# Reordering the first half and splitting the down products of experts 3 to 6 in a block of attention and a mixture of experts on eight cores

## The chip, the cores and the metric

The kernel runs on the 8 cores of one Trainium2 chip. Each core computes 256 of the 2048 rows and all weights go to every core; the cores exchange nothing. The metric is the device time of the slowest core in microseconds. A core has the engines TensorE (PE in the profile; PEld is its weight load), VectorE (DVE), ScalarE (ACT), GpSimd (POOL) and SyncE (SP, which issues transfers).

## The reference

For rows of 128 features: a modulation from c, attention within groups of four rows, and eight dense experts weighted by a router. Cut to what matters:

```python
mod = silu(c) @ wmod                     # six vectors: sa, ca, ga, sb, cb, gb
ga = sign(ga) * max(|ga|, 0.25)          # gb likewise
h = layernorm(x) * (1 + ca) + sa
qk = h @ proj_qk_w.T + proj_qk_b         # then q, k by in_proj; v from proj_v likewise
o = softmax(q k^T / 4, own row masked) @ v     # 8 heads of 16, groups of 4 rows
x = x + ga * (o @ out_proj_w.T + out_proj_b)
h = layernorm(x) * (1 + cb) + sb
cw = softmax(h @ w_router) * softmax(h @ w_gating / 0.1); cw /= sum(cw)
out = sum over e of cw[e] * ((silu(h @ w_gate[e]) * (h @ w_up[e])) @ w_down[e])   # 128 -> 512 -> 128
x = x + gb * out
```

## The kernel before

Everything of a core stays in SBUF: two tiles of 128 rows (N = 256 columns once transposed). The program is written out per engine, and each engine works through its instructions in that order; semaphores tie them together. There is no scheduler.

**First half.** SP issues x, mod_a, attn_qk, attn_v, then, once attn_qk has landed, late and the eight experts. TensorE starts with matmuls on zeros (`warm`, L405 to L407, numbers in the table WARM) and has more of them at the places "mod", "k", "probs", "x1", "x2" and "h2". Then come the modulation of the first layer norm (L491, wants mod_a), the product of the qk weights (L496), transposes of the normalised rows (L501), the transposed and modulated rows hT by ACT (L348, both halves, and a copy of 64 columns for the groups' wrap), q and k (L508, L509), ga and the joint v weights (L513, L514). DVE forms key times query (`prod`, L625), TensorE sums it per head (scores, L522), DVE and ACT make the softmax, DVE weighs v (`pv`, L644), TensorE sums and transposes to oT (L551), ACT adds the value bias (L370), TensorE projects (L556). The value bias b_v comes from L526 behind the scores; the second modulation (mod_b: gb, sb, cb) from L536; POOL clamps ga and gb and makes ga_diag (L312), which out_w's product (L540) wants. POOL also raises the variance to -1/2 (`rstd_of`, L270), for both layer norms. DVE takes the statistics (L611), and after two more transposes and modulation (L379, L769) h2 is there.

**Mixture stage.** 512 hidden features of an expert are two pairs of 2 x 128; 16 pairs p in all. `up` (experts 0 to 2) does the g and u products in fp32, where each matmul is two passes of the array. `up_split` (experts 3 to 7) does three rounded matmuls for one: the weights and h2 are each a rounded part (fp32r, hi) and a rest (lo), and lo*hi + hi*hi + hi*lo is summed (`three`, L426 to L431). The rounded weights come from ACT (L332, one part of 128x512 at each pair, table HI_AT), the rests from POOL (`split_low`, L247). After g comes ACT's silu (L339), after u DVE's product act_f (`times`, L691). `down` (L473 to L483) adds act_f times the down weights, in fp32 for experts 0 to 6, three pairs late (LAG = 3), between the u products of p and the g products of p+1. Two banks each for g, u and the experts' sums e; four buffers for act_f (RING). For pairs 5 to 8 TensorE also spreads the router weights (cwB, L585), which ACT copies out. DVE adds an expert's sum, weighted, to acc (`take` L698, `add` L706). Expert 7 goes another way (its weight is put into h2w before, and `down_last`, L417, yields the output's orientation).

Of the kernel before, what the change touches and what calls it, by code (L numbers as in the profile page):

```python
# [70 lines left out]
def adaln_block(nc, xs, mod_a, attn_qk, attn_v, late, experts, out_t):  # L71
# [14 lines left out]
    GROUPS = 2 * TILES  # L86
    assert D == P and N == TILES * P

    with ExitStack() as ctx:
# [111 lines left out]
        stats_done, moments_done, var_ready, rstd_ready, xn_ready, xT_up, h_ready, h_wrapped = (  # L201
            sem("stats_done"), sem("moments_done"), sem("var_ready"), sem("rstd_ready"), sem("xn_ready"), sem("xT_up"), sem("h_ready"), sem("h_wrapped"))
        q_up, k_up, q_done, prod_done, scores_up, arg_ready, exp_done, probs_ready, v_up = (
            sem("q_up"), sem("k_up"), sem("q_done"), sem("prod_done"), sem("scores_up"), sem("arg_ready"), sem("exp_done"), sem("probs_ready"), sem("v_up"))
        pv_done, oT_up, oT_ready, proj_up, x1_ready, centred, x2_by_act, x2_by_dve, x2T_up, h2_by_act, h2_by_dve = (
            sem("pv_done"), sem("oT_up"), sem("oT_ready"), sem("proj_up"), sem("x1_ready"), sem("centred"), sem("x2_by_act"), sem("x2_by_dve"),
# [8 lines left out]
            sem("g_up"), sem("u_up"), sem("silu_done"), sem("act_done"), sem("down_up"), sem("last_up"))  # L215
        part_done, acc_done, out_done = sem("part_done"), sem("acc_done"), sem("out_done")
# [49 lines left out]
        def _(pool):  # L266
# [13 lines left out]
            def gate(i):  # L280
# [39 lines left out]
            for i in range(2 * (E - FIRST_SPLIT)):  # L320
                split_low(pool, i)

        @block.scalar
        def _(act):
            parts = [0]

            def split_to(end):

                for i in range(parts[0], end):
                    e, m = divmod(i, 2)  # L330
                    act.wait_ge(w_in[e + FIRST_SPLIT], 16)
# [21 lines left out]
            act.wait_ge(ga_up, 1)  # L353
# [50 lines left out]
        def _(pe):  # L404
# [28 lines left out]
            def up_split(p):  # L433
# [3 lines left out]
                if p % PAIRS_E == 0:  # L437
                    pe.wait_ge(w_lo_done, 2 * (e - FIRST_SPLIT) + 1)
# [406 lines left out]
```

## Time and profile before

| | us |
|---|---|
| three timed runs | 67.09, 68.19, 68.30; median 68.19 |
| the profiled execution | 67.47 |
| its span on the slowest core (core 2) | 65.3; the other cores 63.8 to 64.8 |
| PE busy (matmuls) | 60.3, 92% of the span |
| PEld, DVE, ACT, POOL busy | 54.6, 31.2, 25.7, 21.9 |
| first product of the mixture stage starts | 21.31 |
| last matmul ends, output transfer starts | 62.95 |
| share of PE in the chain that ended last | 81% |

Matmuls overlap in the array, so a group's mean duration is longer than the distance from one start to the next. The chain of waits gives that distance: it follows the work that ended last, and each row has its start, its share of the chain's time, and engine, tile and line. In the groups of instructions the idle time stands behind the busy time, with the engine that ended it.

### The profile page before, as it was taken

How to read it: one execution, taken by the hardware profiler on the slowest of the kernel's cores; microseconds unless marked ns; L12 is line 12 of the kernel's file. 1: busy time of each engine (PE TensorE's matmuls, PEld its weight loads, DVE VectorE, ACT ScalarE, POOL GpSimd, SP SyncE). 2: the span in 40 equal slices, each digit the busy share in tenths (PEclk: the TensorE clock that was granted, in tenths of full speed). 3: DMA queues.
4: the chain of work that ended last, by engine and by line, in shares of the span. 5: the costliest groups of instructions: out<-in, count | busy, mean ns of one | idle time of the engine just before them, and what ended most of it. 6: DMA issues, size and time to landing. Idle time of an engine off the chain costs nothing.

```text
span 65.3 us, 1078 instructions; the slowest of 8 cores (63.8 to 65.3 us)
## 1 busy us (share of the span) xinstructions
PE 60.3 (92%) x378; PEld 54.6 (84%) x378; DVE 31.2 (48%) x93; ACT 25.7 (39%) x52; POOL 21.9 (33%) x40
## 2 busy tenths in 40 slices
PE   3979978999998999999999999999999999999950
PEld 3959957999795888888878898989999999999940
DVE  1057217381164188786046424540890953548540
ACT  5210164290435248660097365666463123303000
POOL 4437924606031000006999926436720000000000
PEclk9999999999999999999999999999999999999999
DMA  0934999998999999950000000000000000000002
GB/s 0 189 75 140 188 185 245 260 354 222 290 346 352 309 339 380 342 219 4 0 0 10 0 0 0 0 0 5 0 0 0 0 0 10 0 0 0 0 0 80
DMA packets 2165, 7.42 MB, mean 114 GB/s; under 512 B 240, under 2 KB 1008, under 8 KB 2160
## 3 DMA queue, kind: packets, MB, share of 16 engines
q1 hardware_dynamic: 2016, 7.29, 37.9%
q10 hardware_dynamic: 144, 0.07, 0.4%
q8 instruction: 3, 0.05, 0.3%
q14 instruction: 2, 0.02, 0.1%
HBM read 7.22 MB, written 0.13 MB: 113 GB/s over the span
## 4 chain that ended last, share of the span: by engine, by line
PE 81%; DMA 5%; ACT 3%; DVE 3%; issue 1%; POOL 1%; SPq 1%; DVEq 0%; ACTq 0%
PE e L424 20%; PE g L424 8%; PE u L424 8%; DMA mod_a_sb<-mod_a 5%; PE g L430 4%; PE g L429 4%; PE u L430 4%; PE u L431 4%; PE u L429 4%; PE g L431 4%; PE m L407 3%; PE m L417 3%; PE m L585 3%; PE m L522 2%; PE g L551 2%; PE g L491 2%
## 5 line engine op out<-in xcount | busy, mean ns | idle before, releaser
L247 POOL TENSOR_TENSOR w_lo<-w_raw,w_hi 128x512 fp32r<-128x512 f32 x10 | 12.8, 1301 | 15.1 <-DVE h_lo L791 10.1
L691 DVE TENSOR_TENSOR act_f<-silu_g,u 128x512 f32<-128x512 f32 x16 | 11.0, 686 | 14.4 <-PE u L431 10.4
L339 ACT ACTIVATE silu_g<-g 128x512 f32<-128x512 f32 x16 | 9.5, 594 | 14.5 <-PE g L431 11.3
L424 PE MATMUL e<-act_f,w_raw 128*128 128x256 f32 x56 | 14.6, 386 | 0.0
L424 PEld LDWEIGHTS e<-act_f,w_raw 128*128 128x128 f32 x56 | 9.8, 189 | 1.4
L407 PE MATMUL m<-idle 128*128 128x128 f32 x42 | 7.9, 347 | 1.1 <-DVE idle L716 1.1
L407 PEld LDWEIGHTS m<-idle 128*128 128x128 f32 x42 | 7.2, 258 | 1.1 <-DVE idle L716 1.1
L429 PE MATMUL g<-h_hi,w_lo 128*128 128x256 f32 x20 | 7.5, 373 | 0.0
L424 PE MATMUL g<-h,w_raw 128*128 128x256 f32 x24 | 6.3, 383 | 0.2 <-ACT h L379 0.2
L424 PE MATMUL u<-h,w_raw 128*128 128x256 f32 x24 | 6.2, 382 | 0.0
L332 ACT ACTIVATE w_hi<-w_raw 128x512 fp32r<-128x512 f32 x10 | 6.2, 621 | 0.0
L430 PE MATMUL g<-h_hi,w_hi 128*128 128x256 f32 x20 | 5.6, 279 | 0.0
L431 PE MATMUL g<-h_lo,w_hi 128*128 128x256 f32 x20 | 5.6, 278 | 0.0
L424 PEld LDWEIGHTS g<-h,w_raw 128*128 128x128 f32 x24 | 4.4, 190 | 0.9 <-ACT h L379 0.4
L424 PEld LDWEIGHTS u<-h,w_raw 128*128 128x128 f32 x24 | 4.5, 190 | 0.6
L698 DVE SCALAR_TENSOR_TENSOR part<-e,gates,cwB 128x256 f32<-128x256 f32 x7 | 3.4, 480 | 2.5 <-PE e L424 2.2
L430 PE MATMUL u<-h_hi,w_hi 128*128 128x256 f32 x16 | 4.5, 279 | 0.0
L429 PE MATMUL u<-h_hi,w_lo 128*128 128x256 f32 x16 | 4.5, 278 | 0.0
L431 PE MATMUL u<-h_lo,w_hi 128*128 128x256 f32 x16 | 4.5, 278 | 0.0
L429 PEld LDWEIGHTS g<-h_hi,w_lo 128*128 128x128 f32 x20 | 3.8, 189 | 0.3
L430 PEld LDWEIGHTS g<-h_hi,w_hi 128*128 128x128 f32 x20 | 3.8, 189 | 0.3
L431 PEld LDWEIGHTS g<-h_lo,w_hi 128*128 128x128 f32 x20 | 3.8, 188 | 0.0
(153 smaller groups left out, 89.8 us busy)
## 6 DMA issues: line engine op xcount, KB each, us to landing
w_raw<-experts SPq DMA_DIRECT2D x8, 768.0 KB, 14.6
late_sb<-late SPq DMA_DIRECT2D x1, 264.0 KB, 3.5
attn_qk_sb<-attn_qk SPq DMA_DIRECT2D x1, 192.0 KB, 3.9
attn_v_sb<-attn_v SPq DMA_DIRECT2D x1, 192.0 KB, 3.9
x<-xs SPq DMA_DIRECT2D x1, 132.0 KB, 2.5
mod_a_sb<-mod_a SPq DMA_DIRECT2D x1, 128.0 KB, 3.6
out_t<-acc SPq DMA_DIRECT2D x1, 64.0 KB, 1.6
out_t<-acc ACTq DMA_DIRECT2D x1, 64.0 KB, 1.6
```

The costliest lines, as they stand in the source:

```text
L247: eng.tensor_tensor(w_lo[:, e, m, :], w_raw[:, e + FIRST_SPLIT, m, :], w_hi[:, e, m, :].bitcast(F32), ALU.subtract).then_inc(w_lo_done, 1)
L332: act.activation(w_hi[:, e, m, :], w_raw[:, e + FIRST_SPLIT, m, :], ACT.Copy).then_inc(w_hi_done, 1)
L339: act.activation(silu_g[:, p % 2, :], g_ps[p % 2][:, :], ACT.Silu).then_inc(silu_done, 1)
L407: pe.matmul(bank[:, 0:P], idle[:, :], idle[:, :], start=True, stop=True)
L417: last = pe.matmul(last_ps[t], w_raw[:, E - 1, 2, tile(first + c)], act_f[:, p % RING, c * N + t * P:c * N + (t + 1) * P], start=p == IN_P ...
L424: return pe.matmul(out, w_raw[:, e, m, tile(chunk)], moving, start=first, stop=end)
L429: pe.matmul(out, w_lo[:, e - FIRST_SPLIT, m, tile(chunk)], hi[:, :], start=True, stop=False)
L430: pe.matmul(out, w_hi[:, e - FIRST_SPLIT, m, tile(chunk)], hi[:, :], start=False, stop=False)
L431: return pe.matmul(out, w_hi[:, e - FIRST_SPLIT, m, tile(chunk)], lo[:, :], start=False, stop=True)
L585: last = pe.matmul(m_ps[(i + 1) % 2][:, c * N:(c + 1) * N], pick_r[:, 2 * i + c, :], cwT[:, :], start=True, stop=True)
L691: dve.tensor_tensor(act_f[:, p % RING, :], silu_g[:, p % 2, :], u_ps[p % 2][:, :], ALU.mult).then_inc(act_done, 1)
L698: dve.scalar_tensor_tensor(out=part[:, e % 2, :], in0=e_ps[e % 2][:, 0:N], scalar=gates[:, GB:GB + 1], in1=cwB[:, e, :], op0=ALU.mult, op1 ...
```

## The change

The table and the code of the first half are put in another order, and eight down products take another form:

- SP issues attn_qk ahead of mod_a, and attn_v waits for attn_qk to have landed.
- WARM: 8 matmuls at the start for 7, 1 at "mod" for 3, 1 at "x1" for 4, and those at "probs" are gone.
- The second half of hT and of oT is made by DVE (the first stays with ACT), each with a semaphore of its own.
- The value-bias product moves from behind the scores to between ga and the joint v weights; ACT's copy of ga waits for it (same bank).
- mod_b's three products move from behind v to behind proj, ACT's copy of them behind x1, and POOL's second rstd ahead of the work on them.
- POOL's memset of pick moves ahead of the first rstd.
- For experts 3 to 6 the down weights are split like the others (14 parts in w_hi and w_lo for 10, HI_AT longer). For pairs 6 to 13 ACT rounds act_f to act_hi (`high`), DVE forms act_lo (`low`), and TensorE runs three rounded matmuls per chunk (`down_split`).

```diff
-HI_AT = {0: 1, 1: 2, 2: 3, 3: 4, 4: 5, 5: 6, 6: 7, 7: 8, 8: 9, 9: 10}
-WARM = {"start": 7, "mod": 3, "k": 1, "probs": 3, "x1": 4, "x2": 3, "h2": 2}
+HI_AT = {0: 1, 1: 2, 2: 3, 3: 5, 4: 6, 5: 7, 6: 8, 7: 9, 8: 10, 9: 11, 10: 13, 11: 14}
+WARM = {"start": 8, "mod": 1, "k": 1, "x1": 1, "x2": 3, "h2": 2}
...
+    SPLITS = [(e, m) for e in range(FIRST_SPLIT, E) for m in range(3 if e < E - 1 else 2)]
+    SPLIT_PAIR = FIRST_SPLIT * PAIRS_E
...
             sp.dma_start(x[:, :], xs).then_inc(x_in, 16)
+            sp.dma_start(attn_qk_sb[:, :], attn_qk).then_inc(attn_qk_in, 16)
             sp.dma_start(mod_a_sb[:, :], mod_a).then_inc(mod_a_in, 16)
-            sp.dma_start(attn_qk_sb[:, :], attn_qk).then_inc(attn_qk_in, 16)
+            sp.wait_ge(attn_qk_in, 16)
             sp.dma_start(attn_v_sb[:, :], attn_v).then_inc(attn_v_in, 16)
-            sp.wait_ge(attn_qk_in, 16)
...
+            def high(p):
+                act.wait_ge(act_done, p + 1)
+                if p >= RING:
+                    act.wait_ge(down_up, p + 1 - RING)
+                act.activation(act_hi[:, p % RING, :], act_f[:, p % RING, :], ACT.Copy).then_inc(hi_done, 1)
...
             for p in range(PAIRS):
+                if SPLIT_PAIR < p <= IN_PARTS:
+                    high(p - 1)
...
+            def down_split(p):
+                e, first = p // PAIRS_E, 2 * (p % PAIRS_E)
+                if p % PAIRS_E == 0:
+                    pe.wait_ge(part_done, e - 1)
+                    pe.wait_ge(w_lo_done, 3 * (e - FIRST_SPLIT) + 3)
+                pe.wait_ge(lo_done, p + 1 - SPLIT_PAIR)
+                for c in range(2):
+                    n = slice(c * N, (c + 1) * N)
+                    last = three(e_ps[e % 2][:, 0:N], e, 2, first + c, (act_hi[:, p % RING, n], act_lo[:, p % RING, n]),
+                                 p % PAIRS_E == 0 and c == 0, p % PAIRS_E == PAIRS_E - 1 and c == 1)
+                last.then_inc(down_up, 1)
...
-                if 0 <= p - LAG < IN_PARTS:
+                if 0 <= p - LAG < SPLIT_PAIR:
                     down(p - LAG)
+                elif SPLIT_PAIR <= p - LAG < IN_PARTS:
+                    down_split(p - LAG)
...
+            def low(p):
+
+                dve.wait_ge(hi_done, p + 1 - SPLIT_PAIR)
+                dve.tensor_tensor(act_lo[:, p % RING, :], act_f[:, p % RING, :], act_hi[:, p % RING, :].bitcast(F32), ALU.subtract).then_inc(lo_done, 1)
...
+            dve.wait_ge(mod_a_ready, 1)
+            dve.wait_ge(xT_up, 2)
+            dve.tensor_scalar(hT[:, tile(1)], xT_ps[1][:, 0:P], mods[:, CA:CA + 1], mods[:, SA:SA + 1], ALU.mult, ALU.add).then_inc(h_by_dve, 1)
...
+            dve.wait_ge(b_v_ready, 1)
+            dve.wait_ge(oT_up, 2)
+            dve.tensor_scalar(oT[:, tile(1)], oT_ps[1][:, 0:P], b_v[:, :], None, ALU.add).then_inc(oT_by_dve, 1)
...
                 times(p)
+                if SPLIT_PAIR < p <= IN_PARTS:
+                    low(p - 1)
```

TensorE between the scores and the mod_b products, before (m, g, u, e are PSUM banks; L531 is v, L536 mod_b, L540 out_w, L542 and L543 proj's x and bias, L551 oT, L556 proj):

```order
L526 MATMUL g<-x,attn_v_sb 128x128 [waits ga_raw]
L531 MATMUL m<-a_qkv,hT 128x128 [waits h_wrapped,bias_ready,a_v_ready]
L531 MATMUL m<-a_qkv,hT 128x128 x3
L536 MATMUL u<-c_silu,late_sb 128x128 [waits late_in]
L536 MATMUL u<-c_silu,late_sb 128x128 x2
L540 MATMUL u<-ga_diag,late_sb 128x128 [waits gate_ready]
L542 MATMUL e<-x,ident 128x128
L543 MATMUL e<-ga_diag,out_b_rep 128x128
L542 MATMUL e<-x,ident 128x128
L543 MATMUL e<-ga_diag,out_b_rep 128x128
L407 MATMUL m<-idle 128x128 [waits arg_ready]
L407 MATMUL m<-idle 128x128 x2
```

The same place now, from behind v on (L562 out_w, L571 oT, L576 proj, L580 mod_b):

```order
L562 MATMUL u<-ga_diag,late_sb 128x128 [waits late_in,gate_ready]
L564 MATMUL e<-x,ident 128x128
L565 MATMUL e<-ga_diag,out_b_rep 128x128
L564 MATMUL e<-x,ident 128x128
L565 MATMUL e<-ga_diag,out_b_rep 128x128
L571 MATMUL g<-ident,pv 128x128 [waits pv_done,b_v_ready]
L571 MATMUL g<-ident,pv 128x128 x2
L571 MATMUL g<-ident,pv 128x128 [waits pv_done]
L571 MATMUL g<-ident,pv 128x128 x2
L576 MATMUL e<-out_wT,oT 128x128 [waits oT_by_act,out_w_ready]
L576 MATMUL e<-out_wT,oT 128x128 [waits oT_by_dve]
L580 MATMUL u<-c_silu,late_sb 128x128 [waits arg_ready]
```

The bias product, mod_b and the warming matmuls are gone from between the scores and oT; mod_b stands behind proj.

ACT over pairs 8 and 9 before:

```order
L339 ACTIVATE silu_g<-g0 128x512 [waits act_done,g_up]
L389 ACTIVATE cwB<-m0 128x512 [waits cwB_up]
L332 ACTIVATE w_hi<-w_raw 128x512 [waits w_in7]
L339 ACTIVATE silu_g<-g1 128x512 [waits act_done,g_up]
L332 ACTIVATE w_hi<-w_raw 128x512 [waits w_in7]
```

and now:

```order
L344 ACTIVATE act_hi<-act_f 128x512 [waits down_up,act_done]
L350 ACTIVATE silu_g<-g0 128x512 [waits act_done,g_up]
L401 ACTIVATE cwB<-m0 128x512 [waits cwB_up]
L337 ACTIVATE w_hi<-w_raw 128x512 [waits w_in6]
L344 ACTIVATE act_hi<-act_f 128x512 [waits down_up,act_done]
L350 ACTIVATE silu_g<-g1 128x512 [waits act_done,g_up]
L337 ACTIVATE w_hi<-w_raw 128x512 [waits w_in6]
```

The copy act_hi of the pair before stands ahead of each silu, and waits for act_f of that pair.

DVE over pairs 8 and 9 now (before, the rows are the same without those of act_lo):

```order
L717 TENSOR_TENSOR act_f<-silu_g,u0 128x512 [waits down_up,silu_done,u_up]
L722 TENSOR_TENSOR act_lo<-act_f,act_hi 128x512 [waits hi_done]
L717 TENSOR_TENSOR act_f<-silu_g,u1 128x512 [waits down_up,silu_done,u_up]
L722 TENSOR_TENSOR act_lo<-act_f,act_hi 128x512 [waits hi_done]
L729 SCALAR_TENSOR_TENSOR part<-e0,gates,cwB 128x256 [waits gb_ready,cwB_ready,down_up]
L737 TENSOR_TENSOR acc<-acc,part 128x256 [waits acc_done,part_done]
L836 TENSOR_TENSOR h2w<-h2,cwB 128x256 [waits h2_by_dve,h2_by_act,cwB_ready]
```

act_lo of pair 7 and 8 stands behind act_f of pair 8 and 9, ahead of part and acc.

## Rows read from the trace of the kernel before

**Rows 1.** The page: TensorE's granted clock in 40 slices, and its busy time.

```profile
PE 60.3 (92%) x378; PEld 54.6 (84%) x378; DVE 31.2 (48%) x93; ACT 25.7 (39%) x52; POOL 21.9 (33%) x40
...
PEclk9999999999999999999999999999999999999999
```

**Rows 2.** The chain of waits in order of time, the start: start us, us, what.

```profile
1.21 3.58 DMA mod_a_sb<-mod_a
...
7.32 0.43 PE u L496 x2
...
7.99 0.79 ACT hT L348 x2
8.83 0.71 PE e L508 x2
```

**Rows 3.** Timeline, L491 on core 2, then on core 1: start us, us, engine, line.

```profile
4.92 1.20 PE L491 MATMUL g<-c_silu,mod_a_sb 128*128 128x128 f32 x4 [0.46 <-DMA mod_a_sb<-mod_a]
...
4.59 0.71 PE L491 MATMUL g<-c_silu,mod_a_sb 128*128 128x128 f32 x4
```

**Rows 4.** The page's DMA issues: KB, us from issue to landing.

```profile
attn_qk_sb<-attn_qk SPq DMA_DIRECT2D x1, 192.0 KB, 3.9
```

**Rows 5.** The chain of waits, from the scores to oT.

```profile
12.35 0.26 PE g L526 x2
...
13.51 0.67 PE u L536 x6
...
15.30 0.67 PE m L407 x6
15.97 1.35 PE g L551 x12
17.34 0.38 ACT oT L370
```

**Rows 6.** Timeline of DVE and POOL in the first half.

```profile
7.79 0.42 DVE L735 COPY a_qkv<-u 128x256 f32<-128x256 f32 x1 [1.48 <-PE u L496]
...
13.92 1.02 DVE L644 TENSOR_TENSOR pv<-m,probs 128x384 f32<-128x384 f32 x2
...
20.73 0.41 DVE L769 TENSOR_SCALAR h<-m,cb_one,raw_mods 128x128 f32<-128x128 f32 x1 [0.52 <-PE g L568]
...
12.31 0.40 POOL L312 TENSOR_TENSOR ga_diag<-ident,gates 128x128 f32<-128x128 f32 x1
```

**Rows 7.** The chain of waits, two pairs of the mixture stage.

```profile
46.80 0.12 PE g L429
...
48.22 0.86 PE e L424 x4
...
55.81 0.12 PE g L429
...
57.17 0.86 PE e L424 x4
```

**Rows 8.** The page's groups: busy us, mean ns of one, idle before.

```profile
L247 POOL TENSOR_TENSOR w_lo<-w_raw,w_hi 128x512 fp32r<-128x512 f32 x10 | 12.8, 1301 | 15.1 <-DVE h_lo L791 10.1
L691 DVE TENSOR_TENSOR act_f<-silu_g,u 128x512 f32<-128x512 f32 x16 | 11.0, 686 | 14.4 <-PE u L431 10.4
L339 ACT ACTIVATE silu_g<-g 128x512 f32<-128x512 f32 x16 | 9.5, 594 | 14.5 <-PE g L431 11.3
...
L332 ACT ACTIVATE w_hi<-w_raw 128x512 fp32r<-128x512 f32 x10 | 6.2, 621 | 0.0
...
L698 DVE SCALAR_TENSOR_TENSOR part<-e,gates,cwB 128x256 f32<-128x256 f32 x7 | 3.4, 480 | 2.5 <-PE e L424 2.2
```

**Rows 9.** Timeline of POOL and DVE about 47 us; acc's durations min/median/max.

```profile
46.46 1.28 POOL L247 TENSOR_TENSOR w_lo<-w_raw,w_hi 128x512 fp32r<-128x512 f32 x1 [0.47 <-ACT w_hi L332]
...
47.09 0.94 DVE L706 TENSOR_TENSOR acc<-acc,part 128x256 f32<-128x256 f32 x1
...
L706 DVE TENSOR_TENSOR acc<-acc,part x7: 420/425/935, 36.0 to 61.7; 128x256 f32<-128x256 f32 x7
```

More of the change, by code:

```diff
@@ L169, in adaln_block @@
         silu_g = sb("silu_g", [P, 2, 2 * N])
+        act_hi = sb("act_hi", [P, RING, 2 * N], F32R)
+        act_lo = sb("act_lo", [P, RING, 2 * N], F32R)
         act_f = sb("act_f", [P, RING, 2 * N])
@@ L243, in split_low @@
         def split_low(eng, i):
-            e, m = divmod(i, 2)
+            e, m = SPLITS[i]
             eng.wait_ge(w_hi_done, i + 1)
-            eng.tensor_tensor(w_lo[:, e, m, :], w_raw[:, e + FIRST_SPLIT, m, :], w_hi[:, e, m, :].bitcast(F32), ALU.subtract).then_inc(w_lo_done, 1)
+            eng.tensor_tensor(w_lo[:, e - FIRST_SPLIT, m, :], w_raw[:, e, m, :], w_hi[:, e - FIRST_SPLIT, m, :].bitcast(F32), ALU.subtract).then_inc(w_lo_done, 1)
         block = ctx.enter_context(nc.Block())
@@ L299, in _ @@
                                pattern=[[HD, HEADS], [0, SPREAD]], channel_multiplier=-1).then_inc(head_set, 1)
+            then(pool.memset(pick[:, :, :], 0.0))
             rstd_of(0)
-            then(pool.memset(pick[:, :, :], 0.0))
             pool.wait_ge(xn_ready, TILES)
@@ L365, in _ @@
             act.wait_ge(b_v_ready, 1)
-            act.wait_ge(mod_b_up, 1)
-            act.activation(raw_mods[:, GB:CB + 1], mod_b_ps[:, 0:3 * P:P], ACT.Copy).then_inc(mod_b_raw, 1)
-            for t in range(TILES):
-                act.wait_ge(oT_up, t + 1)
-                act.activation(oT[:, tile(t)], oT_ps[t][:, 0:P], ACT.Identity, bias=b_v[:, :]).then_inc(oT_ready, 1)
+            act.wait_ge(oT_up, 1)
+            act.activation(oT[:, tile(0)], oT_ps[0][:, 0:P], ACT.Identity, bias=b_v[:, :]).then_inc(oT_by_act, 1)
             for t in range(TILES):
@@ L424, in exact, with three @@
                 return pe.matmul(out, w_raw[:, e, m, tile(chunk)], moving, start=first, stop=end)
-            def three(out, e, m, chunk, moving):
+            def three(out, e, m, chunk, moving, first=True, end=True):
                 hi, lo = moving
-                pe.matmul(out, w_lo[:, e - FIRST_SPLIT, m, tile(chunk)], hi[:, :], start=True, stop=False)
-                pe.matmul(out, w_hi[:, e - FIRST_SPLIT, m, tile(chunk)], hi[:, :], start=False, stop=False)
-                return pe.matmul(out, w_hi[:, e - FIRST_SPLIT, m, tile(chunk)], lo[:, :], start=False, stop=True)
+                pe.matmul(out, w_lo[:, e - FIRST_SPLIT, m, tile(chunk)], hi, start=first, stop=False)
+                pe.matmul(out, w_hi[:, e - FIRST_SPLIT, m, tile(chunk)], hi, start=False, stop=False)
+                return pe.matmul(out, w_hi[:, e - FIRST_SPLIT, m, tile(chunk)], lo, start=False, stop=end)
             def up_split(p):
@@ L504, in _ @@
             last.then_inc(bias_up, 1)
-            pe.wait_ge(h_ready, TILES)
+            pe.wait_ge(h_by_act, 1)
+            pe.wait_ge(h_by_dve, 1)
             pe.wait_ge(a_qk_ready, 1)
@@ L532, in _ @@
             last.then_inc(v_up, 1)
+            pe.wait_ge(gate_ready, 1)
             pe.wait_ge(late_in, 16)
-            for slot, i in enumerate((GB, SB, CB)):
-                last = pe.matmul(wide(mod_b_ps, slot), late_w[i], c_silu[:, :].to_broadcast([P, P]), start=True, stop=True)
-            last.then_inc(mod_b_up, 1)
-            pe.wait_ge(gate_ready, 1)
             pe.matmul(out_w_ps[:, 0:D], out_w, ga_diag[:, :], start=True, stop=True).then_inc(out_w_up, 1)
@@ L554, in _ @@
             for t in range(TILES):
-                pe.wait_ge(oT_ready, t + 1)
+                pe.wait_ge((oT_by_act, oT_by_dve)[t], 1)
                 pe.matmul(proj_ps[t][:, 0:D], oT[:, tile(t)], out_wT[:, :], start=False, stop=True).then_inc(proj_up, 1)
+            pe.wait_ge(arg_ready, 1)
+            for slot, i in enumerate((GB, SB, CB)):
+                last = pe.matmul(wide(mod_b_ps, slot), late_w[i], c_silu[:, :].to_broadcast([P, P]), start=True, stop=True)
+            last.then_inc(mod_b_up, 1)
             warm(WARM["x1"], score_ps)
```

46 lines of the change are left out of this document (23 added, 23 removed).

## The prediction

> **What bounds the kernel now.** I read the page's busy shares first: TensorE (PE) is busy 92% of the span of 65.3 us, and no other engine that computes as much as half of it [rows 1]. So the question is which TensorE work goes away, and whether what replaces it on the other engines keeps up. Next the chain of waits in order of time, since the change touches three stretches of it. From 4.79 to 8.83 us the chain runs from the landing of mod_a over two modulation products, three warming matmuls, the qk product and the transposes to hT on ACT [rows 2]. From 12.35 to 17.32 it is TensorE in a row, without a gap, until the attention output oT; only then come short hand-overs to ACT and VectorE (DVE) [rows 5]. From 21.3 to 62.9 it is TensorE alone: the 16 pairs of the mixture stage. There a pair without the cwB products is 12 rounded matmuls and then 4 passes of an unrounded down product (an fp32 matmul runs as two passes) [rows 7].
>
> **Baseline of the sum.** The profiled execution took 67.47 us for its 65.3 us span. The three timed runs have a median of 68.19 (67.09 to 68.3), 0.7 above it.
>
> **Down products of experts 3 to 6.** Eight down pairs (6 to 13) go from 4 unrounded passes to 6 rounded matmuls. The unrounded four take 0.86 us [rows 7]. The rounded ones are read from the g and u products of the same shape: 46.80 to 48.22 is twelve in 1.42 us, 0.118 each; 55.81 to 57.17 is twelve in 1.36, 0.113 each [rows 7]. Six are 0.71 or 0.68, so a pair gains 0.15 to 0.18 us; three of the eight lie in the slower stretch, five in the quicker one. Sum 1.35 us, bounds 1.2 and 1.45. The Trainium skill (TensorE: Matmul & The Clock Gate, Back-to-back issue gap) gives about 109 ns for 256 columns; an estimate from it would be 8 x (0.86 - 0.65) = 1.7 us. The rows show more per matmul than that, and I keep to them.
>
> **What this asks of the others.** Each of the eight pairs adds an ACT copy act_hi and a DVE subtract act_lo of 128x512; eight is also the number of their waits. The nearest rows: ACT's w_hi copy of that shape 0.621 us, DVE's act_f of that shape 0.686 [rows 8]. act_f reads one operand from PSUM, act_lo both from SBUF, so I take 0.69 and bound the wait below. POOL and ACT get four more weight parts each (14 for 10) at 1.301 and 0.621 [rows 8]. The new TensorE period from pair 9 on is 1.41 + 0.71 = 2.12 us, later 2.04. ACT per pair: silu 0.594 + act_hi 0.621 + one part 0.621 = 1.84 (one pair has two parts and the h2w copy, and is over); POOL 1.30; DVE act_f + act_lo = 1.38, plus in every second pair part and acc, 0.48 + 0.43 [rows 8, 9], so 1.83 on average. All fit, none by much. Two things are new in the order. ACT does act_hi of the pair before ahead of silu, so a ring closes that TensorE isn't in: act_f, act_hi, silu, act_f. It costs 0.686 + 0.621 + 0.594 = 1.90 us at most, under 2.04. And TensorE's down product waits for act_lo; that has two pairs of lead: act_lo of pair p follows act_f of p+1, the down product follows the u products of p+3. The weights are early: the last part of now is made at 46.46 and wanted after 55.81 [rows 7, 9], and the four more, at one or two per pair, still come pairs ahead. How far may act_f slip before TensorE feels it? It is wanted by the u products of p+2, which start two down products, two g products and one u product, 3.5 us, behind the end of those of p; less act_f itself that leaves 2.8 us. Price of all this on the path: nothing, upper bound 0.6 us near the end, where act_lo of pair 13 has only some 0.3 us of lead.
>
> **Between scores and oT.** TensorE loses the value-bias product here (0.26), the three mod_b products (0.67) and three warming matmuls (0.67) [rows 5]. Gone from this place are 1.60 us. Behind them stands pv: DVE starts it at 13.92 and its two halves end at 14.94, about 14.43 for the first [rows 6]. TensorE, left with v (from 12.61 to 13.51, 0.90) and the out_w and proj group (14.18 to 15.30, 1.12), would be free at 12.35 + 0.90 + 1.12 = 14.37. So oT starts at 14.5, not 15.97, and ends at 15.85, not 17.32: 1.47 us. What is next late is pv, 0.1 us away. The other condition is ga_diag on POOL, ready at 12.71 [rows 6]; its chain starts about 0.25 later, as raw_mods now waits for the bias product too, and out_w wants it at 13.24. The value-bias product moves to before the scores, where TensorE waits for prod anyway, so it costs from 0 to its own 0.26; 0.03, as I see about 0.2 of waiting there. The second half of oT goes to DVE: a DVE copy of this shape with a scalar takes 0.41 (h), ACT's oT 0.38 [rows 5, 6]; it also stands ahead of the first statistics. Bounds -0.1 and +0.1, taken as 0. mod_b fills the place of three of the four warming matmuls behind proj, so that place is as long as before. On POOL the second rstd now comes before mod_b's gate work and no longer can wait for it; on ACT raw_mods stands after x1, where ACT would otherwise wait for rstd. Sum of the stretch 1.45, bounds 1.25 and 1.5.
>
> **hT on two engines.** ACT now does the first half only and DVE the second, after its a_qkv copy of 0.42 at 7.79 [rows 6]: 8.14 + 0.41 = 8.55, product at 8.6 instead of 8.83 [rows 2]. Gain 0.2; bounds 0, if the two halves still come one after the other, and 0.4, half of hT's 0.79.
>
> **The start.** The mod_a transfer goes behind attn_qk, which is larger. On this core mod_a lands at 4.79 [rows 2], attn_qk at 1.68 + 3.9 = 5.6 with attn_v behind it [rows 4]. Now mod_a is third and attn_v waits: I put it between these, 5.3, 0.5 later. Against it stand two warming matmuls less, 0.8 us at the pace of this stretch (six passes from 6.12, where L491 ends, to 7.32), 0.45 at the full one (0.67 for six) [rows 2, 3, 5]. One more warming matmul at the head ends near 4.95, before mod_a. The clock: the granted clock reads nine tenths or more all along [rows 1], yet the four passes of L491 take 1.20 here and 0.71 on core 1 [rows 3], so on this core they run at the lower of TensorE's two levels, 1.2 and 2.4 GHz, and the time of the rise differs between cores. Since the slowest core counts, and this one was slow for that reason, I take a gain of 0.2, bounds -0.7 and +0.8. attn_v, now issued at about 5.2, is wanted at 9.3; POOL's pick memset ahead of rstd runs while the input is on its way. Both 0.
>
> **Sum.** 1.35 + 1.45 + 0.2 + 0.2 = 3.2 us. From the profiled execution 64.3; from the median 65.0. I say **64.6**.
>
> **Rivals.**
>
> *Late clock.* With TensorE idle from 4.95 to 5.3 and again before q, the level could rise some 3 us later than now. For: this core has an idle slot of 0.46 before L491 and runs it at half pace, core 1 has none and runs it at nearly full pace [rows 3]. Against: at 7.32 this core's qk product does its two passes of 256 columns in 0.43, as fast as the e passes later [rows 2, 7]. The work up to the k product, about 2.2 us at the full level, would take twice that, of which 0.6 is in the sum: +1.6, so 66.2. Chance 10%.
>
> *DVE and POOL in each other's way, and slower.* The trace has it: acc started at 47.09, in the midst of w_lo (46.46, 1.28 us), and took 0.94 instead of 0.43; it ended 0.3 after w_lo [rows 9]. The Trainium skill (SBUF — State Buffer, Who interferes with whom) says that a DVE tensor_tensor with both inputs in SBUF contends with a GpSimd instruction that reads SBUF, and whoever starts first keeps the other out. By that rule, the trace agrees. In this change ACT hands POOL its part just before DVE reaches act_lo, in step, so act_lo of pairs 8 to 11 can lose up to 1.2 us each. Worked out: over two pairs DVE has 2 x 1.38 + 0.91 = 3.7 us of its own against TensorE's 4.3; w of waiting at each of the three SBUF-only instructions makes 3.7 + 3w. Over the three double pairs with POOL at work the slip is 3 x (3w - 0.6), less 2.8 of lead. With the 0.5 us of the row it is 2.7, all within the lead: no loss. At w = 1.3, a whole w_lo each time, it is 9.9 - 2.8 = 7.1 us, 71.5 in the end, slower than before. It turns at w = 0.86, where 3.2 us are eaten. For: the pattern is in step. Against: when acc meets POOL's idle time it waits for nothing, and each waiting op shifts the next out of step. Chance 5%.
>
> *The ring sets the pace.* Hand-overs of 0.05 to 0.1 us in act_f, act_hi, silu bring 1.90 to 2.1 or more; with act_lo in DVE's way to 2.3. Over eight pairs at 0.25 each 2 us, minus what the lead hides: about 65.8. Chance 8%.
>
> **Numbers.** Forecast 77%, with its own range 63.5 to 65.8 (the bounds of the start and of the median against the profiled run). The range for 8 in 10 takes in most of the late-clock and ring cases: **63.4 to 66.2**. Two per cent of 68.19 is 1.36 us, about what a measurement of this kernel can tell from no change; faster means under 66.8. Chances: faster 0.87, within 2% 0.08, slower 0.05.
>
> **What would show it.** In the chain after: g and u products of pairs 10 to 13 followed by six e products of 0.11 to 0.12 each, no wait for act_lo or silu; period 2.1. oT products to start within 0.2 us of the first pv's end, without warming matmuls ahead. The chain from the last oT product to the first g product as long as now (5.3 us from 15.97). The q product 0.6 us after the transposes. In DVE's rows act_lo 0.69, or up to 1.9 where it meets w_lo. Wrong would be: TensorE idle slots in the mixture stage released by act_lo, silu or act_f; L491 after 5.8; matmuls of 128x128 at 420 ns after 8 us; out_w waiting for gate_ready.

## The result, and the profile after

The changed kernel takes 70.05 us (median of 4 runs, 69.79 to 70.93) against 67.85 (4 runs, 67.09 to 68.30) for the kernel before: ratio 1.0415, 95% interval 1.0369 to 1.0461. It is slower by 2.2 us where 3.2 us of gain were forecast. Here and below a median is of all executions, and a ratio leaves out those in which one die ran at a lower clock and over 1% longer, or which took over 1.5% more than the fastest of their kernel. The profiled execution took 69.79 us, with a span of 67.7 us.

The page of the changed kernel: busy time, two lines of busy tenths, the granted clock, then groups of instructions.

```profile
PE 59.7 (88%) x380; PEld 54.0 (80%) x380; DVE 40.9 (60%) x103; ACT 31.3 (46%) x62; POOL 27.2 (40%) x44
...
PE   3984999998989999999999999999995968993950
...
PEclk9999999999999999999999999999999999999999
...
L252 POOL TENSOR_TENSOR w_lo<-w_raw,w_hi 128x512 fp32r<-128x512 f32 x14 | 18.0, 1311 | 15.8 <-DVE h_lo L830 8.7
L717 DVE TENSOR_TENSOR act_f<-silu_g,u 128x512 f32<-128x512 f32 x16 | 10.9, 684 | 9.6 <-PE u L443 5.6
L722 DVE TENSOR_TENSOR act_lo<-act_f,act_hi 128x512 fp32r<-128x512 f32 x8 | 7.6, 947 | 0.0
L344 ACT ACTIVATE act_hi<-act_f 128x512 fp32r<-128x512 f32 x8 | 5.0, 629 | 3.9 <-DVE act_f L717 3.9
L737 DVE TENSOR_TENSOR acc<-acc,part 128x256 f32<-128x256 f32 x7 | 5.2, 738 | 0.2
```

PE fell from 92% to 88% of the span [rows 1], and its line has holes in the last quarter. act_lo was to take 0.69 us and takes 0.947 on average; acc, which read 420, 425 and 935 ns [rows 9], has a mean of 738 ns. The operations of the same engines that stand in the same queues, act_f (684) and act_hi (629), take what they should.

The first product of the mixture stage and DVE's last addition, on the slowest core (0): start, duration.

```profile
21.25 1.13 PE L436 MATMUL g<-h,w_raw 128*128 128x256 f32 x4 [0.16 <-ACT h L389]
...
64.96 0.73 DVE L744 SCALAR_TENSOR_TENSOR acc<-m,gates,acc 128x128 f32<-128x128 f32 x2 [0.46 <-PE m L429]
```

I call the distance between the starts of these two the length of the mixture stage: 43.71 us here; on core 2 of the kernel before it is 41.26, and all eight cores of either kernel agree with theirs within 0.05. So 2.45 us were lost in the stage, and on the slowest core the first half gained nothing: its first product starts at 21.25, before at 21.31. What TensorE waits for from 34 us on (total, times, longest):

```profile
PE e L441 <- DVE act_lo L722: 1.1, 1, 1.1
...
PE e L441 <- DVE part L729: 0.8, 1, 0.8
...
PE u L441 <- DVE act_f L717: 0.7, 1, 0.7
```

Before, there is no such wait. DVE, then POOL, then ACT about the first two of these waits (core 0, timeline):

```profile
45.92 0.69 DVE L717 TENSOR_TENSOR act_f<-silu_g,u 128x512 f32<-128x512 f32 x1 [1.41 <-PE u L443]
46.52 1.73 DVE L722 TENSOR_TENSOR act_lo<-act_f,act_hi 128x512 fp32r<-128x512 f32 x1
48.17 0.47 DVE L729 SCALAR_TENSOR_TENSOR part<-e,gates,cwB 128x256 f32<-128x256 f32 x1
48.68 1.42 DVE L737 TENSOR_TENSOR acc<-acc,part 128x256 f32<-128x256 f32 x1
50.02 1.51 DVE L836 TENSOR_TENSOR h2w<-h,cwB 128x256 f32<-128x256 f32 x1
51.45 0.67 DVE L717 TENSOR_TENSOR act_f<-silu_g,u 128x512 f32<-128x512 f32 x1
52.05 0.68 DVE L722 TENSOR_TENSOR act_lo<-act_f,act_hi 128x512 fp32r<-128x512 f32 x1
53.37 0.69 DVE L717 TENSOR_TENSOR act_f<-silu_g,u 128x512 f32<-128x512 f32 x1 [0.64 <-PE u L443]
53.97 1.75 DVE L722 TENSOR_TENSOR act_lo<-act_f,act_hi 128x512 fp32r<-128x512 f32 x1
55.65 0.47 DVE L729 SCALAR_TENSOR_TENSOR part<-e,gates,cwB 128x256 f32<-128x256 f32 x1
```

```profile
46.40 1.30 POOL L252 TENSOR_TENSOR w_lo<-w_raw,w_hi 128x512 fp32r<-128x512 f32 x1 [0.47 <-ACT w_hi L337]
48.52 2.73 POOL L252 TENSOR_TENSOR w_lo<-w_raw,w_hi 128x512 fp32r<-128x512 f32 x2 [0.82 <-ACT w_hi L337]
53.87 1.30 POOL L252 TENSOR_TENSOR w_lo<-w_raw,w_hi 128x512 fp32r<-128x512 f32 x1 [2.63 <-ACT w_hi L337]
```

```profile
45.21 0.60 ACT L350 ACTIVATE silu_g<-g 128x512 f32<-128x512 f32 x1
45.70 0.62 ACT L337 ACTIVATE w_hi<-w_raw 128x512 fp32r<-128x512 f32 x1
...
52.70 0.58 ACT L350 ACTIVATE silu_g<-g 128x512 f32<-128x512 f32 x1
53.17 0.62 ACT L337 ACTIVATE w_hi<-w_raw 128x512 fp32r<-128x512 f32 x1
```

Read them side by side. w_lo starts at 46.40 and ends at 47.70; act_lo, begun 0.12 behind it, takes 1.73. At 52.05 POOL is idle, and act_lo takes 0.68. At 53.97 it is again 0.10 behind a w_lo, and takes 1.75. acc and h2w meet the two parts of 48.52 to 51.25 and take 1.42 and 1.51 for some 0.42.

Two chains run side by side: silu, act_f, act_lo on DVE and silu, w_hi, w_lo on ACT and POOL. (act_f also wants its u product; at 45.92 that ended last, 0.07 behind the silu, at 53.37 the silu did.) act_f and w_hi differ by 0.07 us, so both times POOL comes first by 0.1.

act_f of pair 10 starts at 51.45, 3.6 us behind the place where its u product gives way to the next (47.84), and the u product of pair 12, which could start at 51.37, waits for it until 52.27; part, and with it the e product that waits for it, come late in the same way: that product starts at 56.17, about 1.0 late.

The third wait, of the last split e product for act_lo, meets nothing on POOL, whose last part ended at 55.18. There the lateness is passed on. act_f at 53.37 had its u product, which its row names, since 50.12, and waited for the silu of 52.70 to 53.28; that silu stood behind act_hi (52.16), and act_hi waited for the act_f of 51.45. So act_f to act_f took 1.92 us, with DVE idle for 0.64 of it, and the same happens from 56.83 to 58.75.

The start (timeline of TensorE, core 0, then core 7): modulation, warming, qk product, transposes, q.

```profile
5.99 1.19 PE L515 MATMUL g<-c_silu,mod_a_sb 128*128 128x128 f32 x4 [1.10 <-DMA mod_a_sb<-mod_a]
6.98 0.63 PE L419 MATMUL m<-idle 128*128 128x128 f32 x2
7.40 1.06 PE L520 MATMUL u<-attn_qk_sb 128*128 128x256 f32 x2
...
9.54 0.73 PE L533 MATMUL e<-hT,a_qkv 128*128 128x256 f32 x1
```

```profile
5.79 0.68 PE L515 MATMUL g<-c_silu,mod_a_sb 128*128 128x128 f32 x4 [0.90 <-DMA mod_a_sb<-mod_a]
6.31 0.39 PE L419 MATMUL m<-idle 128*128 128x128 f32 x2
6.53 0.60 PE L520 MATMUL u<-attn_qk_sb 128*128 128x256 f32 x2
...
8.01 0.67 PE L533 MATMUL e<-hT,a_qkv 128*128 128x256 f32 x2 [0.22 <-DVE hT L769]
```

mod_a now lands at 5.9 us on core 0 (issued at 1.69, 4.2 on its way; before 4.79 [rows 2]). TensorE has waited 1.10 us by then, and cores 0, 2 and 6 run the next 3.5 us at half pace (1.06 against 0.60 for the same two matmuls). q comes 3.5 us behind the modulation there, 2.2 on cores 3, 4, 5 and 7, 2.7 on core 1. From q on, the first half is shorter as meant: q to first g product 11.44 us on six cores (11.71 and 11.83 on cores 0 and 2, whose slower pace reaches beyond q), before 12.48. On core 0 that is 0.77 us gained behind q against 0.71 lost up to it. On core 7, TensorE and DVE at the attention output:

```profile
13.78 1.58 PE L571 MATMUL g<-ident,pv 128*128 128x128 f32 x12 [0.20 <-DVE pv L670]
15.29 1.06 PE L576 MATMUL e<-out_wT,oT 128*128 128x128 f32 x4
```

```profile
13.07 1.02 DVE L670 TENSOR_TENSOR pv<-m,probs 128x384 f32<-128x384 f32 x2
```

The warming matmuls ahead of oT are gone, and TensorE waits 0.20 us for pv in their place.

### The profile page after: what moved, and what is told of

Its sections match the earlier page's. It is cut to its first block and busy times, and to the rows that moved or that the text cites. A ratio compares the mean times of both kernels' runs of the same rounds, so it can differ in the third digit from the quotient of the medians.

```text
span 67.7 us, 1118 instructions; the slowest of 8 cores (64.5 to 67.7 us)
## 1 busy us (share of the span) xinstructions
PE 59.7 (88%) x380; PEld 54.0 (80%) x380; DVE 40.9 (60%) x103; ACT 31.3 (46%) x62; POOL 27.2 (40%) x44
## 5 line engine op out<-in xcount | busy, mean ns | idle before, releaser
L252 POOL TENSOR_TENSOR w_lo<-w_raw,w_hi 128x512 fp32r<-128x512 f32 x14 | 18.0, 1311 | 15.8 <-DVE h_lo L830 8.7
L337 ACT ACTIVATE w_hi<-w_raw 128x512 fp32r<-128x512 f32 x14 | 8.5, 621 | 0.0
L722 DVE TENSOR_TENSOR act_lo<-act_f,act_hi 128x512 fp32r<-128x512 f32 x8 | 7.6, 947 | 0.0
L344 ACT ACTIVATE act_hi<-act_f 128x512 fp32r<-128x512 f32 x8 | 5.0, 629 | 3.9 <-DVE act_f L717 3.9
L436 PE MATMUL e<-act_f,w_raw 128*128 128x256 f32 x24 | 6.6, 396 | 0.0
L441 PE MATMUL e<-act_hi,w_lo 128*128 128x256 f32 x16 | 4.7, 295 | 1.9 <-DVE act_lo L722 1.1
L737 DVE TENSOR_TENSOR acc<-acc,part 128x256 f32<-128x256 f32 x7 | 5.2, 738 | 0.2
L436 PEld LDWEIGHTS e<-act_f,w_raw 128*128 128x128 f32 x24 | 4.2, 189 | 1.0
L441 PEld LDWEIGHTS e<-act_hi,w_lo 128*128 128x128 f32 x16 | 3.0, 187 | 2.3 <-DVE act_lo L722 1.3
L443 PE MATMUL e<-act_lo,w_hi 128*128 128x256 f32 x16 | 4.5, 280 | 0.0
```

Of the source, the lines that this page charges most:

```text
L252: eng.tensor_tensor(w_lo[:, e - FIRST_SPLIT, m, :], w_raw[:, e, m, :], w_hi[:, e - FIRST_SPLIT, m, :].bitcast(F32), ALU.subtract).then_inc ...
L337: act.activation(w_hi[:, e - FIRST_SPLIT, m, :], w_raw[:, e, m, :], ACT.Copy).then_inc(w_hi_done, 1)
L344: act.activation(act_hi[:, p % RING, :], act_f[:, p % RING, :], ACT.Copy).then_inc(hi_done, 1)
L436: return pe.matmul(out, w_raw[:, e, m, tile(chunk)], moving, start=first, stop=end)
L441: pe.matmul(out, w_lo[:, e - FIRST_SPLIT, m, tile(chunk)], hi, start=first, stop=False)
L443: return pe.matmul(out, w_hi[:, e - FIRST_SPLIT, m, tile(chunk)], lo, start=False, stop=end)
```

## Experiments

"Stage" is the length of the mixture stage as above; "q to g" is the time from the q product to the stage. Each group of runs had one chip.

**First group: the change taken apart.** e1 has the new first half and the down products of before:

```diff
-    SPLITS = [(e, m) for e in range(FIRST_SPLIT, E) for m in range(3 if e < E - 1 else 2)]
+    SPLITS = [(e, m) for e in range(FIRST_SPLIT, E) for m in range(3 if 3 <= e < 3 else 2)]
+    SPLIT_END = 3 * PAIRS_E
```

(the new condition never holds, so every expert has two rounded parts and no down product is split), and HI_AT of before. e2 has the first half of before and the new down products. e3 is the changed kernel with one line of POOL replaced:

```diff
-eng.tensor_tensor(w_lo[...], w_raw[...], w_hi[...].bitcast(F32), ALU.subtract)
+eng.memset(w_lo[...].bitcast(F32), 0.0)
```

e4 is the changed kernel with the transfer order of before.

> The new first half with the mixture stage of before (no down product split). Theory (the loss is in the mixture stage: the subtractions on VectorE wait for GpSimd's): the stretch from the first g product to the last matmul is 41.6 us as before, so the time is that of before give or take 0.6, since the first half gains about 1.1 us behind the q product and gives it back at the start on the slowest core (mod_a lands up to 1.1 us later). Rival (the first half is what costs): slower than before by 1 us or more.

> The first half of before with the down products of experts 3 to 6 split. Theory: mixture stage 44.1 us against 41.6, time 70.3, about 2.4 above before; act_lo up to 1.75 us where it meets w_lo. Rival (the split costs only together with the earlier start of the new first half, for instance through late expert weights): within 1 us of before.

> The changed kernel with GpSimd's subtractions replaced by writes of zeros to w_lo, of the same size and with the same waits: GpSimd reads nothing from SBUF there (this leaves out the rests of the weights). Theory (the lock between the two engines): every act_lo takes 0.69, acc 0.43, and of the 3.1 us of TensorE's waits in the mixture stage at most 0.5 is left; mixture stage 41.0, time about 3 us under the changed kernel's 70.05, so 67. Rival (VectorE's own load or the ring act_f, act_hi, silu is too long): the waits of TensorE stay at 2 us or more and the time at 69 or above.

> The changed kernel with the transfers in the order of before (mod_a, attn_qk, attn_v, then the wait). Theory (the order makes mod_a land later): L515 starts between 4.7 and 5.0 on all cores instead of 4.4 to 6.0, so the slowest core gains 0.8 us: 69.2. Rival (the landing times scatter whatever the order): no change, 70.0.

| | us, median | ratio to before | q to g | stage | TensorE waits in it |
|---|---|---|---|---|---|
| e1 | 66.45 | 0.981 (0.974 to 0.988) | 11.44 | 41.26 | 0 |
| e2 | 71.37 | 1.040 (1.026 to 1.053) | 12.48 | 43.70 | 2.6 |
| e3 | 65.83 | 0.972 (0.958 to 0.985) | 11.44 | 40.21 | 0 |
| e4 | 68.57 | none | 11.44 | 43.71 | 2.6 |

(e4 has no ratio.) The executions that the ratios use are 65.70 and 66.00 for e1, 69.38 and 70.12 for e2, 64.83 and 65.56 for e3, and 66.96 to 67.20 for the kernel before; e4 has 67.80 and 68.12 of that kind. The two halves of the change have opposite signs: the first half alone is 1.9% faster (interval 1.2 to 2.6%, so not surely by 2%), the split alone 4.0% slower (2.6 to 5.3%), with the same three waits. e1, e3 and e4 all came out faster than I had expected (67.1 give or take 0.6, 67 and 69.2 us). e3 does everything but read on POOL:

```profile
L252 POOL MEMSET w_lo<- 128x512 f32 x14 | 7.1, 525 | 22.9 <-ACT w_hi L337 14.2
...
L722 DVE TENSOR_TENSOR act_lo<-act_f,act_hi 128x512 fp32r<-128x512 f32 x8 | 5.5, 685 | 0.0
```

act_lo is at 685 ns in all eight, the waits are gone, and the stage is 1.05 us under before and 3.50 under the changed kernel. DVE's added load is the same in e3, so it isn't the load. A memset is also shorter (0.53 for 1.31), but the two still run at the same time, and act_lo doesn't lengthen. On core 0, DVE and POOL:

```profile
44.76 0.69 DVE L722 TENSOR_TENSOR act_lo<-act_f,act_hi 128x512 fp32r<-128x512 f32 x1
...
44.62 0.53 POOL L252 MEMSET w_lo<- 128x512 f32 x1 [1.24 <-ACT w_hi L337]
```

Three of the eight act_lo of every core overlap a memset so, and take 0.683 to 0.690; the other five take 0.682 to 0.687. In the changed kernel two of eight overlap a subtraction and take 1.72 to 1.75.

e4 has the modulation at 4.67 to 4.97 (changed kernel: 4.40 to 6.04) and q at 8.09 at the latest (9.56). But e1 and e3, which have the new transfer order on the same chip, start the modulation at 5.07 to 5.55 and have q at 8.48 at the latest: like with like, the order is worth some 0.4 us of q.

**Second group: who has to move.** e5 is e4 with the parts rounded earlier:

```diff
-HI_AT = {0: 1, 1: 2, 2: 3, 3: 5, 4: 6, 5: 7, 6: 8, 7: 9, 8: 10, 9: 11, 10: 13, 11: 14}
+HI_AT = {0: 1, 1: 2, 2: 3, 3: 8, 4: 9, 5: 10, 6: 12, 7: 13, 8: 14}
```

e6 splits the down products of experts 5 and 6 only (four pairs, 12 parts, rounded at pairs 0 to 8), with mod_a first. e7 is the changed kernel with

```diff
-dve.tensor_tensor(act_lo[...], act_f[...], act_hi[...].bitcast(F32), ALU.subtract)
+dve.memset(act_lo[...].bitcast(F32), 0.0)
```

and e8 is e1 with mod_a first and WARM "start" 7.

> The changed kernel with the transfer order of before (mod_a ahead of attn_qk), and ACT rounds the weight parts of the later experts two to three pairs sooner (HI_AT), so that POOL's 14 subtractions follow each other and end near 48 us of the span for near 55. No work is added or removed. Theory (POOL's reading subtraction holds VectorE up where the two meet, and the tail has no slack for it): act_lo of pairs 11 to 13 come back to 0.69 us, TensorE's waits in the mixture stage are 0.5 us or less in sum for 2.6, and the stretch from the first mixture product to the last acc is 40.3 to 41.0 us for 43.71; the time is 65.6 to 66.4 us beside the 68.57 us of the same kernel with the late parts. Rival (VectorE simply has too much to do behind pair 10, whoever else is at work): the waits stay at 2 us or more and the time at 68 us or more. Third possibility: the meetings only move to the earlier pairs, where the three matmuls of a down product wait in the same way: waits of 1 to 2 us, now between 40 and 48 us of the span.

> Only the down products of experts 5 and 6 (pairs 10 to 13) are split, experts 3 and 4 stay unrounded; 12 parts for 14, and the last is rounded at pair 12; transfer order of before. Theory: each split down product is worth 0.16 us of TensorE, so four are worth 0.6 us; POOL ends its parts near 50 us, ahead of most of the added work on VectorE, and at most one meeting is left (0 to 0.5 us): first mixture product to last acc 40.6 to 41.2 us. Rival (load of VectorE at the tail): the added work stands just where the last waits were, so the stretch is 42 us or more, as long as a kernel that splits eight.

> The changed kernel, in which VectorE's subtraction for act_lo is replaced by a memset of the same 128x512 tile, which reads nothing; left out is the rest of the activations. POOL's subtractions stay. Theory (two engines that both read and write SBUF alone hold each other up): act_lo no longer meets w_lo, so the waits on act_lo and part go; acc and h2w still meet it (1.4 to 1.5 us each near 49 to 51 us), so the wait on act_f may stay in part: TensorE's waits 0 to 1.0 us for 2.6, first mixture product to last acc 40.4 to 41.8 us for 43.7. Rival (acc and h2w alone are what makes VectorE late): the waits keep 1.5 us or more.

> The first half of the change alone, with the down products of before, the transfer order of before and 7 warming matmuls at the start for 8. Theory: the modulation product starts at 4.3 to 4.9 us (before 4.25 to 4.92), the stretch from q to the first mixture product is 11.44 us as in the run of the first half with the new transfer order, and the time is 0.5 to 1.0 us under that one's 66.45 us: 65.5 to 66.0. Rival (the start is set by something else, such as the gap from the modulation to q): the time is 66.3 or more.

The chip of this group and of the next granted every kernel, the one before too, a lower clock for some 10 us of the stage; so here only cores with equal granted clock are compared. Medians: e5 66.91 (ratio 0.953, 0.943 to 0.962), e6 68.12 (0.968, 0.950 to 0.985), e8 69.38 (0.984, 0.967 to 1.002); e7 67.31, with no ratio. On cores 4 to 7 at a mean clock of 0.954 to 0.957 the stage is 42.5 in e5, 42.5 in e7 and 43.6 in e8. e5 does all the work of e4 and TensorE waits for nothing; it is 1.05 us under e8, the very difference of e3 to before. The times of e5 and e8 and the stages of e5, e6 and e7 are over what I expected, which was worked out at a granted clock of 1.00.

e7 leaves POOL's 14 subtractions where the change has them, and all three waits are gone. h2w (0.41) no longer meets them, since DVE isn't late; acc still does, for less (mean 506 ns, on core 4 0.52 at 47.89 and 0.71 at 52.34). My rival, that acc and h2w alone suffice, is refuted only with a caveat: the memset is itself 0.2 us shorter (0.485 for 0.685), and part behind it 0.36 for 0.47, so DVE has less to do in e7. What e7 can't part, e9 and e10 do, with the same work in both.

In e6 no act_lo meets a w_lo, and TensorE waits for nothing. e6's cores have other clocks: on cores 0 to 3 (0.947 to 0.949) its stage is 43.4, e8's 43.9 to 44.0 at 0.945 to 0.953. That fits the 0.6 of four pairs, no more than that. e8's modulation starts at 4.25 to 4.99, as foreseen; its time missed the forecast, which the clock of the stage doesn't let me judge.

**Third group: the candidate beside its two neighbours.** e9 is e5 with WARM "start" 7; e10 is e9 with the table HI_AT of the change and differs in nothing else; e11 is e8 again.

> The candidate: the change with mod_a first, the weight parts rounded early, and 7 warming matmuls at the start. Theory: no wait of TensorE in the mixture stage; at a granted clock of 1.00 in that stage the stretch from the first mixture product to the last acc is 40.2 us (as in the run without POOL's reads), 1.05 us under before; with 1.04 us from the first half the time is 2.0 to 2.7 us under the kernel before (ratio 0.960 to 0.970). It also beats the same kernel with late parts by 3.5 us (2.6 of waits and what follows them), and the first half alone by about 1.05 us. Rival (the early parts make POOL and VectorE meet on pairs 6 to 8 instead, and now it costs): a wait of 0.5 us or more there.

> The same kernel as the candidate but for the table HI_AT, which is that of the change (late parts). Theory: the three waits are back, 2.6 us in sum, the stretch is 43.7 us, and the time is 3.3 to 3.6 us above the candidate's on the same chip. Rival (the waits were of the start's time or of the transfers, and the table has little to do with them): less than 1 us between the two.

> The first half alone with 7 warming matmuls and mod_a first, once more, on the chip of the candidate, as its last run had a lower granted clock in the mixture stage. Theory: 0.9 to 1.3 us above the candidate, the stretch of the mixture stage 41.26 us at a granted clock of 1.00, and 1.2 to 1.6 us under the kernel before. Rival (once the clock is equal, splitting eight down products is worth nothing): within 0.3 us of the candidate.

Medians: e9 66.90 (7 runs; ratio 0.953, 0.947 to 0.959), e10 70.19 (1.006, 0.999 to 1.014), e11 69.27 (0.983, 0.968 to 0.999). TensorE on core 5 by stretches of e9, then of e10: us, PE busy, granted clock, DMA share, GB/s.

```profile
30.00:40.00 10.00, 10.00 (x51) 0.81 0.00 1
40.00:50.00 10.00, 10.00 (x72) 0.98 0.01 2
50.00:60.00 10.00, 10.00 (x88) 1.00 0.01 2
```

```profile
30.00:40.00 10.00, 10.00 (x51) 0.81 0.00 2
40.00:50.00 10.00, 10.00 (x74) 0.97 0.01 2
50.00:60.00 10.00, 8.32 (x70) 1.00 0.01 2
```

The clock is the same, and e10 has 1.7 us without work from 50 to 60: the three waits are back (1.1, 0.9 and 0.7 us). On cores 4 to 7 the stage is 42.5 in e9, 46.0 in e10 and 43.6 in e11: that one table is worth 3.5 us of the stage and 3.3 of the median, and the split, once nothing waits, 1.05. e9 on core 5, DVE, while POOL works without a pause:

```profile
40.17 0.69 DVE L717 TENSOR_TENSOR act_f<-silu_g,u 128x512 f32<-128x512 f32 x1 [2.66 <-PE u L443]
40.77 1.53 DVE L722 TENSOR_TENSOR act_lo<-act_f,act_hi 128x512 fp32r<-128x512 f32 x1
42.23 0.47 DVE L729 SCALAR_TENSOR_TENSOR part<-e,gates,cwB 128x256 f32<-128x256 f32 x1
42.74 1.00 DVE L737 TENSOR_TENSOR acc<-acc,part 128x256 f32<-128x256 f32 x1
43.67 0.67 DVE L717 TENSOR_TENSOR act_f<-silu_g,u 128x512 f32<-128x512 f32 x1
44.27 1.17 DVE L722 TENSOR_TENSOR act_lo<-act_f,act_hi 128x512 fp32r<-128x512 f32 x1
46.16 0.69 DVE L717 TENSOR_TENSOR act_f<-silu_g,u 128x512 f32<-128x512 f32 x1 [0.72 <-PE u L443]
46.76 0.68 DVE L722 TENSOR_TENSOR act_lo<-act_f,act_hi 128x512 fp32r<-128x512 f32 x1
```

```profile
27.98 18.61 POOL L252 TENSOR_TENSOR w_lo<-w_raw,w_hi 128x512 fp32r<-128x512 f32 x14 [8.74 <-DVE h_lo L830]
```

POOL is through at 46.59. Up to there act_lo takes 1.53 and 1.17 and acc 1.00, behind it 0.68; act_f and part, which read one operand from PSUM, take 0.69 and 0.47 either way. POOL waits for DVE too: its subtractions that start at 41.73, 43.42 and 44.88 take 1.74, 1.47 and 1.71 us, and the eleven ahead of them 1.26 to 1.28 (one 1.47). So the meetings are still there, three of them in these rows; but they are over before act_f of pair 9 (46.16), where DVE has idle time (2.66 and 0.72 us) and TensorE's down products wait for nothing.

e9 is faster than the kernel before and than e10, which is the changed kernel but for the start. The gain over before is 4.1 to 5.3% on this chip by the ratio, more than the 3 to 4% expected. Between the medians it is 3.3 us, between those of the executions that a ratio uses 2.8 (66.78 and 69.59); 2.1 of it are in stretches that both chips showed (1.04 behind q, 1.05 in the stage). The rest I leave open. So too with e11: its median lies 2.4 us over e9's where 0.9 to 1.3 were expected, and on core 0 its stage is 44.25 at a mean clock of 0.948, e9's 42.44 at 0.945; on the cores with an even clock the difference is 1.05.

## Why the prediction was wrong

- **Down products, 1.35.** Measured, where nothing waits (e3), 1.05. The six rounded matmuls of a pair are 0.118 us each as foreseen, 0.70 in all against 0.86, eight times 0.16. What I did not foresee: the quicker pace of the g and u products in the later pairs, 1.36 for twelve [rows 7], isn't there in the changed kernel. It runs them in 1.42 throughout, which is 0.06 less gained in each of four or five pairs. Why the pace changes at all stays open (below).
- **What this asks of the others: "nothing, upper bound 0.6".** This is the step that failed. It cost 3.50 us (43.71 less 40.21), of which 2.6 stand in the three waits. Product by product beside e3, on core 0, the three that waited start 0.90, 1.00 and 1.27 us later than in e3, and what stands behind each of them loses another 0.08, 0.15 and 0.11. The last of them stands where only 0.3 us of lead had been seen (0.23 in e3: act_lo ends at 57.15, the product starts at 57.38). The other durations were right one by one; but act_lo was priced at 0.69 although the rival below had the row that said otherwise.
- **The rival "DVE and POOL in each other's way, and slower", 5%.** This is what happened. Its price per meeting was set at the row's 0.5 us, since "each waiting op shifts the next out of step". The row's acc had begun 0.63 us into its w_lo, so its 0.5 was what was left of the part, not the price of a meeting. And the shift doesn't come: DVE's act_lo and POOL's w_lo are released by chains of like length, 0.1 us apart, so as long as DVE keeps up each meeting costs nearly a whole w_lo (1.05, 1.07). When DVE is late it meets the next part instead. Not counted were h2w, another operation with both operands in SBUF, of which 1.1 us were lost, and the two parts in a row that ACT issues at pair 10. The lead of 2.8 us was right: act_f of pair 10 started 3.6 us behind its u product, 0.8 more than the lead, and TensorE stood for 0.9. The worked end of 71.5 stood for 1.3 us at each of nine instructions; it was some 1.0 to 1.1 at five (acc at 41.83 with 1.47, and the four above), and 70.05. By the rule of the Trainium skill (SBUF — State Buffer, Who interferes with whom) a tensor_tensor with two SBUF inputs contends with a GpSimd instruction that reads SBUF and not with one that only writes it, and a DVE instruction with one SBUF input, outside the two-port modes, does not contend. The runs agree with each part: act_lo took 0.683 to 0.690 beside POOL's memsets in e3, and 1.17 to 1.75 beside its subtractions in the rows above; act_f and part are unchanged in e9.
- **Between the scores and oT, 1.45.** Measured 1.21 from q to oT (5.77 for 6.98), and 1.04 to the stage. On core 7 pv runs 13.07 to 14.1 and the first oT product starts at 13.78, 0.15 us behind the end of its first half (13.63). That place is right: pv is what is late next. But oT then takes 1.51 us up to the projection instead of 1.38 (core 7 of the kernel before), which I had not priced. That is not the second pv, which ended in time (14.10): the first pass takes 0.07 longer to the next one than the others do, and ACT's oT starts 0.06 later behind the first half. The bias and mod_b products' new places cost nothing that I can see. The mechanism was right, the term too large by 0.4 (with hT's 0.2, which falls ahead of q, apart).
- **hT on two engines, 0.2.** From modulation to q it is 2.2 us on the four cores at full pace, before 3.06 at best; as two warming matmuls less are in it, I cannot part the two.
- **The start, +0.2.** On the slowest core q comes 0.7 us later (9.54 for 8.83). That takes in the gain by hT, so the start by itself lost 0.7 to 0.9, at the far end of my bounds or past it. mod_a landed at 5.9, not at 5.3: I had put it under 5.6, the landing of the larger transfer in the order of before, and third in the queue it took 4.2 us, though attn_qk now took only 2.5. "L491 after 5.8" was on my list of signs against. By e4 against e1 and e3 on one chip, the transfer order is worth 0.4 us of q on the slowest core; the rest of this kernel's delay, 9.56 against their 8.48, stands beside the half pace below and is not parted further.
- **The rival "late clock", 10%.** In part it came: on three of eight cores the matmuls from 5.7 to 9.5 us ran at half pace, 1.3 us more from modulation to q than on the others. The kernel before had it on its slowest core too, up to the qk product at 7.16 to 7.32 [rows 2, 3], so only a part of the 1.3 shows in the difference.
- **"The ring sets the pace", 8%.** By itself it doesn't: in e3 and e9 act_f, act_hi and silu run without holding TensorE. But the 1.90 us that I worked out for it are real (1.92 measured), and once DVE is late the ring keeps it from catching up, as shown above for the third wait. How much it adds no run parts from the meetings.

Against the profiled execution (67.47) the sum is: first product of the stage 0.06 earlier, the stage 2.45 longer, 2.4 in the span and 2.32 in the time (69.79). The 0.06 is what is left of 0.77 gained behind q and 0.71 lost ahead of it.

## What to carry to other kernels

When work goes to an idle engine, look at what it shares with its neighbour, not only at its busy share. Take every DVE instruction with both operands in SBUF beside a reading POOL instruction at the full length of the POOL instruction, ask what releases the two (chains of like length from one event mean that they meet each time), and put such POOL work where DVE has slack, as early as its inputs allow. And when halves of a change can be run apart, each has its own sign: here -1.9% and +4.0%. A transfer that the first product wants goes first in its queue, even when a larger one seems to be wanted nearly as soon: here the product started at 4.67 to 4.97 us with it first, and at 5.07 to 5.55 with it behind the larger one.

## What the runs showed of the hardware

- **Half pace under a clock line of nines.** The granted clock of the page is nine tenths or more all through the start of the changed kernel, while L520's two matmuls take 1.06 us on core 0 and 0.60 on core 7. The durations of like matmuls tell the level there, 1.2 or 2.4 GHz; the line doesn't.
- **A pace that switches.** With fp32 down products between them, the twelve g and u matmuls of a late pair come in 1.36 us in place of 1.42 (before, from pair 12 on; e8 on core 0 from pair 11, on core 6 from pair 12). With rounded down products they stay at 1.41 to 1.42 on all cores of e3, and nearly so elsewhere: on core 1 of e9 those of the last pair come in 1.36. The granted clock of before and e3 is 1.00. The cause wasn't found.
- **A granted clock of 0.81 for some 10 us.** On one chip e9, e10 and e11 had it on core 5 from 30 to 40 us, and 0.97 to 1.00 again from 40 us on, with TensorE at work throughout but for e10's waits; a stage was longer by 2.3 us for it (e9 42.5, e3 40.21 on another chip, the same work on TensorE). Differences between kernels at equal clock stayed the same: 1.05 and 3.5 us.
